# Attention with expert routing: macro blocks written out, and a maximum pass that runs twelve units ahead instead of sixteen

## The diff under test

The loops over macro blocks become Python loops, so that every macro block is written out on all engines. The maximum pass is twelve blocks ahead: key steps 0 to 4 hold blocks 12 to 31 of the next unit, key steps 5 to 7 blocks 0 to 11 of the unit after it. The rows of the maxima are joined in key step 5 (before: 4), transposed inside key step 6 between its two pairs of scores (before: at the end of key step 5), and copied after the second block of key step 6 (before: after its first).

```diff
         PER_KT = MAX_BLOCKS // KT
-        block_plan = [[(1 if kt < KT // 2 else 2, (kt * PER_KT + n + MAX_BLOCKS // 2) % MAX_BLOCKS) for n in range(PER_KT)]
+        AHEAD_KT = 5
+        AHEAD = MAX_BLOCKS - AHEAD_KT * PER_KT
+        block_plan = [[(1 if kt < AHEAD_KT else 2, (kt * PER_KT + n + AHEAD) % MAX_BLOCKS) for n in range(PER_KT)]
                       for kt in range(KT)]
...
-                with eng.Fori(lo, hi) as m:
+                for m in range(lo, hi):
                     run(m, proj, epi, first, last)
...
-                with sp.Fori(lo, hi) as m:
+                for m in range(lo, hi):
                     macro(m, *flags)
...
-            for i in range(MAX_BLOCKS // 2):
+            for i in range(AHEAD):
                 max_block(1, 1, i)
...
                     for kt in range(KT):
-                        if kt == KT // 2 and not (last and uu >= 2):
+                        if kt == AHEAD_KT and not (last and uu >= 2):
...
                         scores(u, kt, 0, slot)
+                        if kt == 6 and has_next:
+                            max_T(u + 1)
                         max_blocks(block_plan[kt][1:2])
...
-                        if kt == 5 and has_next:
-                            if epi:
-                                pe.wait_ge(s["ln_steps"], e * LN_STEPS + 1)
-                            max_T(u + 1)
+                        if kt == 5 and epi:
+                            pe.wait_ge(s["ln_steps"], e * LN_STEPS + 1)
...
-            for i in range(MAX_BLOCKS // 2):
+            for i in range(AHEAD):
                 max_of_block(1, i, 1)
...
-                if at == (4, 0) and has_next:
+                if at == (5, 0) and has_next:
                     join_max(u + 1, (uu + 1) % 2)
-                if at == (6, 0) and has_next:
+                if at == (6, 1) and has_next:
                     keep_max(u + 1)
```

## The computation

```python
q, k, v = (split_heads(x @ w.T * s + b) for w, s, b in qkv)      # 16 heads of 8
attn = softmax(einsum('bhqd,bhkd->bhqk', q, k) / sqrt(8))
x = layernorm(x + (einsum('bhqk,bhkd->bhqd', attn, v) @ w_o.T * s_o + b_o))
pr, idx = top_k(x @ Wr + br, 2)
cw = onehot(idx) weighted by softmax(pr)
y = sum over e of ((silu(x @ W1[e] + b1[e]) * (x @ W2[e] + b2[e])) @ W3[e] + b3[e]) * cw[:, e]
out = layernorm(x + y)
```

## Baseline

| what | value |
|---|---|
| time, median of 3 runs (lowest to highest) | 1198.52 us (1195.77 to 1199.77) |
| time of the profiled execution, and its span | 1195.59 us, 1193.8 us |
| TensorE matmuls busy | 1058.6 us, 89% |
| VectorE busy | 908.9 us, 76% |
| ScalarE busy | 686.8 us, 58% |
| GpSimd busy | 357.4 us, 30% |
| mean granted TensorE clock | 0.933 |

### Profiler output for the unedited kernel

One profiled execution on the slowest core, in us unless ns is written; L12 is line 12 of the kernel. 1 busy time (PEld: TensorE's weight loads), 2 busy tenths in 40 slices (PEclk: granted clock), 3 DMA queues, 4 the chain that ended last, 5 costly groups with the idle time before them and its releaser, 6 DMA issues.

```text
span 1193.8 us, 25142 instructions
## 1 busy us (share of the span) xinstructions
PE 1058.6 (89%) x6443; PEld 468.8 (39%) x6444; DVE 908.9 (76%) x2474; ACT 686.8 (58%) x1052; POOL 357.4 (30%) x752
## 2 busy tenths in 40 slices
PE   3589999999999899899999989999996199999980
PEld 2122223333333233233323222222223099999980
DVE  3678888888888788788888868888853466666655
ACT  1026666666666566566666656666674055555544
POOL 5001111434333334334322323322242223333333
PEclk9559999999999899899999989999997599999995
DMA  4851121222113121211112311111020244444425
GB/s 117 206 174 31 31 67 43 54 46 64 36 37 82 23 56 43 70 35 39 51 46 38 60 40 35 37 37 35 7 78 8 77 153 156 167 160 163 164 105 211
DMA packets 57515, 91.96 MB, mean 77 GB/s; under 512 B 12390, under 2 KB 34534, under 8 KB 55126
## 3 DMA queue, kind: packets, MB, share of 16 engines
q1 hardware_dynamic: 50492, 79.38, 24.1%
q0 software_dynamic: 4464, 9.45, 2.4%
q10 hardware_dynamic: 2480, 2.24, 0.7%
HBM read 48.68 MB, written 18.37 MB: 56 GB/s over the span
## 4 chain that ended last, share of the span: by engine, by line
PE 80%; DVE 8%; issue 4%; DMA 3%; SPq 2%; POOL 1%; ACT 1%; DVEq 0%; ACTq 0%; POOLq 0%
PE block_ps L394 23%; PE acc L419 21%; PE score L408 16%; PE score L569 9%; DVE block_max L763 5%; PE block_ps L577 2%; PE acc L577 2%; PE misc L427 1%; PE misc L385 1%; DVE stats L1043 1%; DMA spare<-in_xT 1%; SPq L354 1%; PE misc L436 1%; DMA k_mem<-k_dram 1%; PE misc L401 0%
## 5 line engine op out<-in xcount | busy, mean ns | idle before, releaser
L763 DVE TENSOR_REDUCE block_max<-block_ps 128x1 f32<-128x512 f32 x1024 | 666.7, 683 | 136.2 <-PE block_ps L394 114.9
L668 ACT ACTIVATE probs<-score 128x1024 f32<-128x1024 f32 x512 | 501.4, 1022 | 278.0 <-PE score L408 277.7
L419 PE MATMUL acc<-probs,v_grp 128*9 128x512 f32 x2048 | 271.1, 602 | 0.4 <-ACT probs L668 0.4
L394 PE MATMUL block_ps<-k_mem,q_mem 72*128 72x512 bf16 x512 | 204.9, 413 | 43.9 <-DVE block_max L763 20.3
L394 PE MATMUL block_ps<-spare,q_mem 72*128 72x512 bf16 x512 | 190.4, 384 | 5.0
L408 PE MATMUL score<-q_mem,k_mem 75*128 75x512 bf16 x512 | 155.5, 385 | 0.0
L408 PE MATMUL score<-q_mem,spare 75*128 75x512 bf16 x512 | 151.5, 379 | 0.3 <-ACT probs L668 0.2
L394 PEld LDWEIGHTS block_ps<-k_mem,q_mem 72*128 72x128 bf16 x512 | 48.8, 100 | 247.7 <-DVE block_max L763 216.0
L394 PEld LDWEIGHTS block_ps<-spare,q_mem 72*128 72x128 bf16 x512 | 48.2, 98 | 200.2 <-DVE block_max L763 195.0
L569 PE MATMUL score<-xT_s,k_mem 128*128 128x128 f32 x952 | 120.3, 278 | 1.6 <-issue 0.5
L569 PEld LDWEIGHTS score<-xT_s,k_mem 128*128 128x128 f32 x952 | 113.4, 194 | 3.4 <-ACT k_mem L691 1.7
(11 more groups left out here) (198 smaller groups left out, 978.0 us busy)
## 6 DMA issues: line engine op xcount, KB each, us to landing
k_mem<-wb SPq DMA_DIRECT2D x48, 324.0 KB
q_mem<-q_dram SPq DMA_DIRECT2D x32, 288.0 KB
k_mem<-k_dram SPq DMA_DIRECT2D x48, 192.0 KB
spare<-k_dram SPq DMA_DIRECT2D x48, 192.0 KB
q_mem<-wb SPq DMA_DIRECT2D x23, 324.0 KB
x_s<-x_disp SPq DMA_DIRECT2D x71, 65.0 KB
spare<-y_disp SPq DMA_DIRECT2D x8, 512.0 KB, 7.0
q_dram<-parts SPq DMA_DIRECT2D x18, 128.0 KB, 2.3
```

Of the source, the lines that this page charges most:

```text
L394: nc.tensor.matmul(block_ps[n][:, :], q_rows[slot][0:ROWS, q:q + P], k_rows[slot][0:ROWS, h, n * HALF:(n + 1) * HALF], start=True, stop=Tr ...
L419: ins = nc.tensor.matmul(acc[32 * h:32 * h + VW, :], v_grp[slot][:, kt, h, :], probs[:, kt % 2, h, :], start=(kt == 0), stop=(kt == KT - 1 ...
L668: nc.scalar.activation(probs[:, kt % 2, 2 * pr:2 * pr + 2, :], score[pr][:, :, :], ACT.Exp, scale=SCALE).then_inc(exp_done[pr], 1)
L763: nc.vector.tensor_reduce(block_max[:, odd, i % 2, i // 2:i // 2 + 1], block_ps[i % 2][:, :], AX.X, ALU.max).then_inc(s["max_done"], 1)
```

## On the chip

The kernel now needs 1.6% less time.

| | before | after |
|---|---|---|
| time, median (lowest to highest) | 1197.91 us (1195.77 to 1199.77, 4 runs) | 1178.54 us (1176.14 to 1179.43, 4 runs) |
| ratio, with its 95% interval | | 0.9836 (0.9813 to 0.9858) |
| span of the profiled execution | 1193.8 us | 1176.9 us |
| instructions | 25142 | 22389 |
| mean granted TensorE clock | 0.933 | 0.945 |

The account below looks back on a forecast made before the run. TensorE, never long without work at 25.66 us a unit, was taken to set the pace, stopping with VectorE at three loop jumps. Sum: 1198.5 - 21.2 (jumps) - 1.4 (opening, net) + 1.5 (units), about 1177 us, range 1170 to 1188.

Parts of the forecast that it names:

- VectorE's jumps back: Ends of passes through the loops over macro blocks 2 to 4 and 5 to 6: three at 7.06 us, 21.2 us gained.
- the steady units: Attention units: same block count, row joins and maxima copy moved; 0 to 0.1 us a unit on VectorE, 1.5 us summed.
- Opening and tail: Four blocks leave the opening, first scores about 2.8 us sooner; they reappear near the end, half given back, 1.4 us net.
- The feared turn: Late maxima make first scores wait 0.8 us in each of 31 units, 25 us, ending at 1202 us; slower overall 0.03.
- Their transfer: Transfer of the maxima's rows in a unit: starts about 1 us later, should still land before the next unit's first scores.

## Looking back

### Why the prediction was right, and which term missed

The forecast was 1177 us (1170 to 1188), faster; measured were 1178.54 us against 1197.91. Up to the last context transpose before the closing epilogue the two traces differ by 19.36 us (893.47 against 874.11 us), and this splits by the kernel with nothing but the loops written out:

| part of the path | gain in us | worked out from |
|---|---|---|
| opening, up to the first context transpose | 3.31 | 190.00 - 186.69; the first scores come 2.93 sooner |
| loops written out | 22.27 | 703.47 before, 681.20 with the loops alone; 20.51 of it jumps |
| shorter lead and later rows in the rest | -6.22 | 681.20 with the loops alone, 687.42 after the whole change |

**The main cause: VectorE's jumps back.** The prediction read the three VectorE waits without a releaser as the ends of loop bodies and priced each at 7.06 us, 21.2 us in all. This was right: the trace of before has a branch on VectorE's sequencer at each, with 5.82, 5.62 and 5.52 us behind them, and the three cost 7.06, 6.73 and 6.72 us by the spacing of equal transposes, 20.5 us. With VectorE's macro blocks alone written out, and every other engine still looping, the kernel took 1176.55 us against 1196.57; with the loops of all engines written out and nothing else 1175.68 us. So it is VectorE's jump and no other engine's. TensorE stopped only because its two block banks were full (at the first jump it waited 5.28 us for VectorE's maximum), and then ran nearly 4 us at a granted clock of 0.50, 1.2 GHz.

The branch itself is not what costs. The expert loop branches ten times on VectorE, back to its top nine times; a branch takes 56 ns, and VectorE's longest waits in that stretch (955 to 1165 us) show none without a releaser. First the branches (duration ns min/median/max, first and last start us), then the waits:

```profile
L239 DVEq COMPARE_BRANCH  x10: 50/56/67, 991.7 to 1145.3; - x10
```

```profile
DVE probs L1005 <- ACT probs L696: 62.0, 70, 1.6
DVE probs L1005 <- PE score L569: 2.9, 1, 2.9
DVE y_t L1015 <- PE block_ps L577: 1.4, 2, 0.7
DVE y_t L1015 <- PE acc L577: 0.7, 1, 0.7
```

That body has 49 recorded VectorE operations, and a macro block 221 (DVE busy us, operations; PEclk, DMA share, GB/s):

```profile
282.85:385.67 102.82, 91.03 (x221) 1.00 0.24 52
973.40:991.70 18.30, 11.87 (x49) 1.00 0.46 157
```

A jump is free over the short body, and over the long one VectorE's next instruction comes 5.5 to 5.8 us later. In each of the three gaps one packet of an instruction queue moved, in the expert loop none from 985 to 1137 us, where all nine jumps lie, and with VectorE alone written out none at the place of the first gap. This fits the Trainium skill, page "Runtime: NRT & Kernel Launch", section "Instruction fetch mechanics": a taken branch whose target lies outside the two code pages that the engine holds has to have that page fetched before it goes on. The traces agree by these packets. They do not name their engine, though, and the one in the first gap took only about 0.7 of the 5.82 us (0.8% of 16 engines), so what fills the rest of the gap stays open. No body between the two lengths was tried.

**The term that missed: the steady units.** The prediction said that the moved row steps cost between nothing and 0.1 us a unit, on VectorE, "some 2 us in all", and its sum took 1.5. Units with an epilogue became 0.20 to 0.21 us longer than with the loops alone (25.78 against 25.57 us, 25.57 against 25.37 us), about 5.3 us over the stretch, and the cause is on TensorE: the transpose of the cut maxima, 0.24 us, was put between scores and a block, where TensorE has no pause. With this one matmul back at the end of key step 5 the units took 25.57 and 25.37 us again and the kernel 1174.32 us. VectorE's moved join and copy cost nothing that shows.

**Opening and tail.** The prediction had the first scores 2.8 us sooner, as the shorter lead takes four blocks out of the opening, and half of that given back at the end, 1.4 us net. They came 2.93 us sooner, and the last unit with blocks gives back 0.97 us (19.56 against 18.59 us between the last two context transposes). This term was right, and its net a little too small: by the table's 3.31 us it was 2.34.

**What was left out.** Units of blocks 2 to 4 took 25.66 us in the loops, 25.66 us with VectorE alone written out, and 25.57 us with all engines written out. Beside the jumps, writing out so gave 1.76 us more (22.27 - 20.51). So it comes nearly all from the engines that still looped with VectorE alone written out; by what, was not tested. Against the terms of the forecast, the jumps brought 0.7 us less, opening and tail 0.9 more, the units 3.8 less, and this unforeseen term 1.8 more. That part of the missed 3.8 us was made up so, and the sum came out 1.5 us from the measured time, was luck.

**The feared turn.** The prediction's strongest way to a slower kernel was that the maxima come so late that every unit's first scores wait, 0.8 us in each. The later rows did not keep the scores waiting. Their transfer started 0.78 us later against the context transpose (353.34 - 341.35 = 11.99 us, before 355.17 - 343.96 = 11.21), and TensorE shows no wait for it between 80 and 860 us; the longer units are the transpose's.

The lead of twelve with the later rows, by itself, makes the kernel slower: with the loops put back the changed kernel took 1202.0 us against 1196.57, ratio 1.0040 (1.0013 to 1.0066). By the traces that is the misplaced transpose and the longer stretches of slow clock, not the lead as such: written out, with the lead of twelve and the transpose back at the end of key step 5, the kernel took 1174.32 us (1173.76 to 1175.84), and with the loops alone written out 1175.68 (1174.11 to 1176.36). These runs overlap, so no gain of the lead is shown.

### What to carry to other kernels

Look for waits without a releaser at the ends of loop bodies, engine by engine: here a jump over a long body stopped VectorE for 5 us, and it was enough to write out that one engine's loop to get the time back. Price the jump by the spacing of one equal instruction across it and within the loop, since the slow clock after the gap is part of the price. The extra matmul of 0.24 us cost nothing that shows where TensorE waited for a bank, and 0.20 to 0.21 us a unit between matmuls that ran back to back, so put it by the timeline and not by the engine's busy share.

### What the runs showed of the hardware that was not expected

- The engines' jumps do not weigh alike: with VectorE written out, TensorE, ScalarE and GpSimd still jumped at the same three places, and together that showed as 0.10 to 0.15 us a jump.
- After a gap of about 5 us on TensorE the granted clock was 0.50 for a stretch that is not constant: counted from TensorE's next matmul, nearly 4 us after the first jump of the kernel before, and about 9 and 13 us after the first and third jumps of the changed kernel with its loops back, with TensorE busy all the while. The kernels with such gaps also scattered more (1194.16 to 1205.71 us in 13 runs, 1197.03 to 1208.81 in 10) than the three without (1173.76 to 1177.28 us in 12 runs).
